# Q and K turned by VectorE blocks and a DRAM round trip instead of TensorE transposes

### What does this kernel compute?

```python
# x (64, 128, 512), ctx_1024 (64, 128, 256); H = 16 heads of D = 128
def xattn(hidden_states, ctx, Wq, Wk, Wv, Wo, gq, gk):
    q = (hidden_states @ Wq).reshape(B, Sq, H, D)
    k = (ctx @ Wk).reshape(B, Skv, H, D)
    v = (ctx @ Wv).reshape(B, Skv, H, D)
    q, k = rmsnorm(q, gq), rmsnorm(k, gk)
    scores = einsum('bqhd,bkhd->bhqk', q, k) / sqrt(D)
    out = einsum('bhqk,bkhd->bqhd', softmax(scores), v)
    return out.reshape(B, Sq, H * D) @ Wo
x = x + xattn(layernorm(x), ctx_1024, Wq, Wk, Wv, Wo, gq, gk)
x = x + moe(layernorm(x), router_w, w1, w2)     # top 2 of 8 experts, silu(gate) * up
```

### What does the change do?

The eight TensorE transposes of Q and K in each unit, and ScalarE's copies around them, are gone. VectorE turns the 32x32 blocks of Q straight from PSUM and of K from SBUF; SyncE writes the turned tile to DRAM and reads it back in four DMAs, one for each group of 32 partitions, in runs of 512 bytes. GpSimd makes K's factor (norm times both gains) and VectorE multiplies K by it. The scores read Q with a step of four elements as their stationary operand. Scores run two units after their projections instead of one, P times V and the output product three instead of two, and the drain of each pass is longer. In pass 2 the router's dot products use another VectorE instruction and are divided over the units otherwise. The double buffers of V become four, and other buffers share room.

```diff
-                DRAIN = 6 if route else 2
+                DRAIN = 7 if route else 4
# SyncE
+                    def send(m, blocks, turned, moved, sent):
+                        wait(sp, turned, m.u + 1)
+                        sp.dma_start(moved[m.s], blocks[:, m.s, :, :, :].rearrange("p j a b -> p (j a b)")
+                                     ).then_inc(sent, 16)
+                    def fetch(m, moved, sent, to, landed):
+                        wait(sp, sent, (m.u + 1) * 16)
+                        by_quadrant = moved[m.s].rearrange("(i c) (j x) -> j c i x", i=4, j=4)
+                        for part in range(4):
+                            sp.dma_start(to[part * 32:part * 32 + 32, m.s, :, :, :].rearrange("p i a b -> p i (a b)"),
+                                         by_quadrant[part]).then_inc(landed[m.s], 16)
+                    def unit(u, it, n):
+                        if there(u, 1):
+                            send(Quad(it, n - 1), q_blocks, q_turned, q_moved, q_sent)
+                            fetch(Quad(it, n - 1), k_moved, k_sent, kT, k_here)
...
+                        if there(u, 1):
+                            fetch(Quad(it, n - 1), q_moved, q_sent, qT, q_here)
+                        if there(u):
+                            send(Quad(it, n), k_blocks, k_turned, k_moved, k_sent)
# TensorE
-                        if there(u, 1):
-                            wait(pe, kt_out, u)
-                            wait(pe, qt_out, u)
-                            wait(pe, exp_done, u - 1)
-                            four(lambda c: pe.matmul(ps_s[:, c], qT[:, c], kT[:, c], start=True, stop=True)
-                                 ).then_inc(s_mm, 1)
+                        if there(u, 3):
+                            wait(pe, pt_out, u - 2)
+                            wait(pe, v_out, u - 2)
+                            wait(pe, o_lo, u - 3)
+                            four(lambda c: pe.matmul(ps_o[:, c], v_sb[:, (n - 3) % VB, c], pT[:, c],
+                                                     start=True, stop=True)).then_inc(o_mm, 1)
+                        if there(u, 2):
+                            m = Quad(it, n - 2)
+                            wait(pe, q_here[m.s], (m.before + 1) * 64)
+                            wait(pe, k_here[m.s], (m.before + 1) * 64)
+                            wait(pe, exp_done, u - 2)
+                            for h in range(4):
+                                mm = pe.matmul(ps_s[:, h * P:(h + 1) * P].rearrange("p (i r) -> p i r", i=4),
+                                               qT[:, m.s, :, :, h].rearrange("p i r -> p (i r)"),
+                                               kT[:, m.s, :, h, :], start=True, stop=True)
+                            mm.then_inc(s_mm, 1)
...
-                            four(lambda c: pe.transpose(ps_kt[:, c], k_sb[:, c], ident[:, :])).then_inc(kt_mm, 1)
...
-                            four(lambda c: pe.transpose(ps_qt[:, c], q_sb[:, c], ident[:, :])).then_inc(qt_mm, 1)
# ScalarE
-                            nc.scalar.activation(q_sb[:, :], ps_q[:, :], ACT.Copy).then_inc(q_out, 1)
-                            nc.scalar.activation(kT[:, :], ps_kt[:, :], ACT.Copy, scale=gqk[:, 2:3]).then_inc(kt_out, 1)
-                            nc.scalar.activation(qT[:, :], ps_qt[:, :], ACT.Copy).then_inc(qt_out, 1)
# VectorE
-                            ins = nc.vector.tensor_tensor_reduce(
-                                out=junk_dve[:, e % (E // 2), :], in0=xn2[:, q.s, :], in1=rw_b[:, e, :], scale=1.0, scalar=0.0,
-                                op0=ALU.mult, op1=ALU.add, accum_out=logits[:, e:e + 1])
+                            ins = nc.vector.scalar_tensor_tensor(
+                                out=junk_dve[:, e % 4, :], in0=xn2[:, q.s, :], scalar=1.0, in1=rw_b[:, e, :],
+                                op0=ALU.mult, op1=ALU.mult, accum_out=logits[:, e:e + 1])
+                    def turn(rows, m, blocks, sent):
+                        wait(dve, sent, (m.u - 1) * 16)
+                        return nc.vector.transpose(blocks, rows.rearrange("p (h j c) -> p h j c", h=4, j=4))
+                        if there(u, 1):
+                            wait(dve, q_sq, u)
+                            m = Quad(it, n - 1)
+                            turn(ps_q[:, :], m, q_blocks[:, m.s, :, :, :].rearrange("p j r h -> p h j r"), q_sent
+                                 ).then_inc(q_turned, 1)
...
+                        if there(u):
+                            wait(dve, k_factor, u + 1)
+                            nc.vector.tensor_tensor(k_sb[:, :], ps_k[:, :], k_sb[:, :], ALU.mult
+                                                    ).then_inc(k_scaled, 1)
+                            wait(dve, k_scaled, u + 1)
+                            m = Quad(it, n)
+                            turn(k_sb[:, :], m, k_blocks[:, m.s, :, :, :].rearrange("p j h r -> p h j r"), k_sent
+                                 ).then_inc(k_turned, 1)
# GpSimd
+                        if there(u):
+                            pool.wait_ge(norm_step, (u + 1) * NORM)
+                            wait(pool, k_turned, u)
+                            nc.gpsimd.tensor_tensor(
+                                heads4(k_sb[:, :]), over_heads(rs[:, 0:4]),
+                                g_rows[:, 2:3, :].broadcast_to([P, 4, P]), ALU.mult).then_inc(k_factor, 1)
```

More of the change, by code:

```diff
@@ L75, in __init__ @@
         self.there = not isinstance(round_, int) or 0 <= self.b < count
+class Quad:
+    def __init__(self, round_, n):
+        self.u, self.s, self.before = round_ * 4 + n, n % 2, round_ * 2 + n // 2
 def heads4(ap):
@@ L113, in build @@
     xT_parts = nc.dram_tensor("xT_parts", (2, T, DIM), F32).ap()
+    q_moved, k_moved = (nc.dram_tensor(f"{n}_moved", (2, P, 512), F32).ap() for n in "qk")
     w1_parts = nc.dram_tensor("w1_parts", (2, E * DIM, I2), F32).ap()
@@ L193, in build @@
             w_raw = sb("w_raw", [P, RAW, DIM])
-            x_in, res_in = sb("x_in", [P, 2, DIM]), sb("res_in", [P, 2, DIM])
-            xn = sb("xn", [P, DIM])
+            rw_b = w_raw
+            assert RAW == E
+            ln_room = sb("ln_room", [P, 4, DIM])
+            x_in, xn, junk_dve = ln_room[:, 0:2, :], ln_room[:, 2, :], ln_room
+            res_in = sb("res_in", [P, 2, DIM])
             xT_h, xT_l = (sb(f"xT_{s}", [P, 2, NXC, P], F32R) for s in "hl")
             cT_h = sb("cT_h", [P, 2, NCC, P], F32R)
[L198 to L201, removed]
+            VB = 4
+            v_sb = sb("v_sb", [P, VB, 512])
+            x_rows = sb("x_rows", [P, 4, DIM])
+            x1, xn2 = x_rows[:, 0:2, :], x_rows[:, 2:4, :]
             c_in = sb("c_in", [P, 2, NCC, P])
             one = sb("one", [P, 1, 1])
-            junk_act = sb("junk_act", [P, 4, P])
+            junk_act = sb("junk_act", [P, 8, P])
             ss = sb("ss", [P, 10])
@@ L211, in build @@
             rs = sb("rs", [P, 10])
-            q_sb, k_sb = sb("q_sb", [P, 512]), sb("k_sb", [P, 512])
-            qT, kT = sb("qT", [P, 512]), sb("kT", [P, 512])
+            k_sb = sb("k_sb", [P, 512])
+            q_blocks, qT = sb("q_blocks", [P, 2, 4, 32, 4]), sb("qT", [P, 2, 4, 32, 4])
+            k_blocks, kT = sb("k_blocks", [P, 2, 4, 4, 32]), sb("kT", [P, 2, 4, 4, 32])
             p_sb, pT = sb("p_sb", [P, 512]), sb("pT", [P, 512])
-            smax, sscale, sbias, den, rden = (sb(n, [P, 4]) for n in ("smax", "sscale", "sbias", "den", "rden"))
+            smax, sbias, den, rden = (sb(n, [P, 4]) for n in ("smax", "sbias", "den", "rden"))
+            sscale = sb("sscale", [P, 2, 4])
             ln1, ln2 = (sb(n, [P, 9]) for n in ("ln1", "ln2"))
-            gqk = sb("gqk", [P, 4])
+            g_rows = sb("g_rows", [P, 3, P])
             logits = sb("logits", [P, E])
@@ L424, in sems @@
                     return [sem(n) for n in names.split()]
[L426 removed]
+                ps_q, ps_k, ps_v, ps_qt, ps_s, ps_pt, ps_o, ps_y = (
                     ctx.enter_context(nc.psum_tensor(f"{n}_{pass_}", [P, 512], F32))
[L428 removed]
+                    for n in ("ps_q", "ps_k", "ps_v", "ps_qt", "ps_s", "ps_pt", "ps_o", "ps_y"))
                 x_here, c_here, res_here = sems("x0 x1"), sems("c0 c1"), sems("res0 res1")
@@ L436, in attention_pass @@
                 w_hi, w_lo = sems("w_hi w_lo")
[L438 to L444, removed]
+                k_mm, v_mm, q_mm, s_mm, pt_mm, o_mm, wo_mm = sems("k_mm v_mm q_mm s_mm pt_mm o_mm wo_mm")
+                k_sq, q_sq, v_out, rs_ln, rs_guess, exp_done, pt_out, o_hi = sems(
+                    "k_sq q_sq v_out rs_ln rs_guess exp_done pt_out o_hi")
+                k_turned, q_turned, k_factor = sems("k_turned q_turned k_factor")
+                q_sent, k_sent = sems("q_sent k_sent")
+                q_here, k_here = (sems(f"{n}0 {n}1") for n in ("q_here", "k_here"))
                 norm_step, max_done, bias_done, k_scaled, rden_done, o_lo = sems(
```

(142 more changed lines are left out.)

157 lines of the change are left out of this document (55 added, 102 removed).

### What does the profiler show before the change?

The page is one execution under the profiler, slowest core; times in us unless marked ns, Lnnn a source line. Parts: engine busy times, 40 slices in busy tenths (PEclk is TensorE's granted clock), DMA queues, the critical chain, the costliest instruction groups (busy, mean ns, idle before and its releaser), DMA issues. The chain is left out here.

```text
span 3974.9 us, 83436 instructions
## 1 busy us (share of the span) xinstructions
PE 3884.6 (98%) x22180; PEld 3379.6 (85%) x22181; DVE 2086.8 (52%) x6804; ACT 2363.0 (59%) x8922; POOL 1143.0 (29%) x1054
## 2 busy tenths in 40 slices
PE   7999999999999997999999999999996999999999
PEld 6888888888888886888888888888885999999998
DVE  4343333333334334777777777777775333333333
ACT  6777777777777776777777777777772222222222
POOL 1222222222222221233233233233232333333333
PEclk9999999999999998999999999999997999999999
DMA  5222222222222223222233223233224655555543
GB/s 166 81 80 91 94 80 82 92 80 80 95 90 80 86 80 121 70 76 77 69 76 82 69 76 77 69 76 82 69 69 131 129 115 120 116 108 110 97 73 54
DMA packets 231568, 354.55 MB, mean 89 GB/s; under 512 B 47439, under 2 KB 92495, under 8 KB 231376
## 3 DMA queue, kind: packets, MB, share of 16 engines
q1 hardware_dynamic: 177728, 286.35, 24.5%
q0 software_dynamic: 34336, 67.28, 9.5%
q10 hardware_dynamic: 19440, 0.15, 0.2%
HBM read 202.78 MB, written 154.55 MB: 90 GB/s over the span
## 5 line engine op out<-in xcount | busy, mean ns | idle before, releaser
L1038 POOL TENSOR_TENSOR p_sb<-p_sb,rden 128x512 f32<-128x512 f32 x256 | 322.2, 1258 | 2159.4 <-DVE rden L978 2159.4
L782 ACT ACTIVATE p_sb<-ps_s,sbias,sscale 128x128 f32<-128x128 f32 x1024 | 454.9, 457 | 52.5 <-DVE sbias L960 52.5
L1007 DVE TENSOR_TENSOR slots<-ps_po,slots 128x512 fp32r<-128x512 f32 x256 | 177.0, 691 | 485.2 <-ACT slots L809 483.1
L865 DVE CUSTOM_DVE_ANT_0 junk_dve<-xn,rw_b 128x512 f32<-128x512 f32 x512 | 425.0, 874 | 2.3
L603 PE MATMUL ps_y<-slots 128*128 128x512 f32 x1024 | 422.1, 412 | 4.2 <-DVE slots L1007 3.5
L603 PE MATMUL ps_q<-slots,xT_h 128*128 128x512 f32 x1024 | 410.9, 401 | 0.0
L605 PE MATMUL ps_y<-slots 128*128 128x512 f32 x1024 | 402.1, 393 | 0.0
L735 ACT ACTIVATE junk_act<-ps_k 128x128 f32<-128x128 f32 x1024 | 268.6, 277 | 222.5 <-PE ps_k L605 222.5
L605 PE MATMUL ps_q<-slots,xT_l 128*128 128x512 f32 x1024 | 400.7, 391 | 0.0
L604 PE MATMUL ps_y<-slots 128*128 128x512 f32 x1024 | 400.2, 391 | 0.0
L604 PE MATMUL ps_q<-slots,xT_h 128*128 128x512 f32 x1024 | 399.8, 390 | 0.0
(11 more groups left out here) (174 smaller groups left out, 10225.0 us busy)
## 6 DMA issues: line engine op xcount, KB each, us to landing
slots<-w_parts SPq DMA_DIRECT2D x64, 352.0 KB, 3.6
x_in<-in_x SPq DMA_DIRECT2D x64, 256.0 KB, 4.2
c_in<-in_ctxT SPq DMA_DIRECT2D x128, 128.0 KB, 3.5
res_in<-in_x SPq DMA_DIRECT2D x64, 256.0 KB, 2.9
xT_parts<-xT_h SPq DMA_DIRECT2D x64, 256.0 KB, 4.3
xT_parts<-xT_l SPq DMA_DIRECT2D x64, 256.0 KB, 4.2
x_half<-x SPq DMA_DIRECT2D x64, 256.0 KB, 3.1
xT_h<-xT_parts SPq DMA_DIRECT2D x64, 256.0 KB, 2.7
```

Source lines behind the costliest of these rows:

```text
L782: ins = nc.scalar.activation(p_sb[:, c], ps_s[:, c], ACT.Exp, bias=sbias[:, h:h + 1], scale=sscale[:, h:h + 1], accum_out=den[:, h:h + 1])
L865: ins = nc.vector.tensor_tensor_reduce(out=junk_dve[:, e % (E // 2), :], in0=xn2[:, q.s, :], in1=rw_b[:, e, :], scale=1.0, scalar=0.0, op0 ...
L1007: nc.vector.tensor_tensor(oT_l[:, :], ps_po[:, :], oT_h[:, :].bitcast(F32), ALU.subtract).then_inc(o_lo, 1)
L1038: nc.gpsimd.tensor_tensor(heads4(p_sb[:, :]), heads4(p_sb[:, :]), over_heads(rden[:, :]), ALU.mult).then_inc(p_scaled, 1)
```

### What were the times without the change?

| | us |
|---|---|
| median of 3 runs (lowest to highest) | 3974.75 (3972.34 to 3974.95) |
| span of the profiled execution | 3974.9 |
| TensorE (PE) busy | 3884.6 (98%) |
| weight loads (PEld) busy | 3379.6 (85%) |
| VectorE (DVE) busy | 2086.8 (52%) |
| ScalarE (ACT) busy | 2363.0 (59%) |
| GpSimd (POOL) busy | 1143.0 (29%) |
| DMA, mean | 89 GB/s, 354.55 MB moved |

### Did it help?

Change in run time: +1.2%.

The kernel after takes 4019.97 us (4018.69 to 4022.37, 4 runs), the one before 3974.85 us (3972.34 to 3975.96, 4 runs). The ratio is 1.0116, with a 95% interval of 1.0101 to 1.013: slower, by 45 us. The profiled execution has a span of 4020.5 us against 3974.9 us.

A forecast was written before the change was run, and what follows sets the result against it. The prediction took TensorE to bound both attention passes, with VectorE in part in pass 2. Its terms were 3975 - 111 (pass 1) - 55 (pass 2) + 12 (drains) = 3821 us, given as 3820 us, range 3730 to 4010 us.

The forecast's parts named there:

- What left TensorE: Both passes: removing the transposes of K and Q saves 0.87 us a unit, 111 us a pass; pass 1 counted in full.
- the sum: Whole kernel: 3975 us before, minus 111 for pass 1, minus 55 for pass 2, plus 12 for drains, gives 3821 us.
- the way to the other side: Both passes: scores cost 0.8 us more and VectorE or a late fetch 0.4 us in each of 256 units; about 4070 us.
- the likeliest case: Whole kernel: 3820 us, with chance 0.70 of being faster by over 0.2%; no added cost for the scores.
- VectorE in pass 2: Pass 2: turns bring VectorE to about 9.9 us a unit, TensorE needs 10.5; VectorE bounds in part, half the gain, 55 us.
- The dot products: VectorE in pass 2: the new ones may be a little shorter than the 0.88 us of the old ones.
- The round trips: Q and K through DRAM: two trips with most of a unit of slack, counted as nothing except 12 us for longer drains.
- the 12 us of the forecast: Ends of the passes: the longer drains add 12 us, the only cost counted in the sum.
- counter-case: Both passes: scores 0.8 us longer plus 0.4 us from VectorE or a late fetch in 256 units, about 4070 us.

### Why was the prediction wrong?

**Outcome and main cause.** The forecast was 3820 us, in a range of 3730 to 4010 us, and faster; the kernel takes 4020 us, 45 us slower than before. The main cause is the stationary operand of the scores, the product of Q and K. Taking every fourth float32 of Q's buffer as weights lengthened a weight load from 192 to 328 ns and the scores of a unit from 0.81 to 1.79 us. That 0.98 us ate the 0.87 us that the removed transposes gave back. With Q read as neighbouring elements (which mixes up its heads), and turns, DMAs and stages as they are, the kernel took 3877 us, inside the forecast's range; the kernel before with nothing but this operand interleaved, by ScalarE's copy, took 4190 us. The rest of the 45 us, 26 us, is the longer filling and draining of the two passes.

**What left TensorE: right.** The forecast took 0.87 us for the transposes of K and Q, and 111 us for pass 1. With Q read densely, the unit of pass 1 fell from 11.58 to 10.68 us, by 0.89 us; 128 times that is 114 us.

**The step that failed: the sum had no term for the scores.** The slower read was named only as part of the way to the other side, "if scores cost 0.8 us more" together with 0.4 us from elsewhere, and left out of the likeliest case; it was 0.98 us of TensorE's time in each of 256 units, about 250 us. The kernel lost 143 us by it (4020 against 3877 us) and not all 250, since pass 2 could not have used the gain (see VectorE, below). Nothing in the trace before showed a stepped stationary operand, so the scores could not be taken over at their old 0.81 us. TensorE's busy share hides this: it stayed at 97 to 98% while what it did changed. The Trainium skill, in "SBUF — State Buffer", section "Door 1: The DMA port swizzle", says that SBUF has 16-byte lines, that full bandwidth needs at least two hits in a line, and counts a step of four float32 as still free. The first two agree with 198 ns for a step of 8 bytes and 328 ns for one of 16; the last does not, and the measured 328 ns decide.

**VectorE in pass 2: right in kind, too small in size.** The forecast had VectorE bound in part and counted half of pass 2's gain, 55 us. With the scores fast, pass 2's unit was 11.42 us against 11.45 before: VectorE's own sum gives back almost all, and the term is about 4 us, not 55. VectorE was put at 9.9 us a unit and was busy for 10.6 us (370 of 400 us in the middle of pass 2). The term was mis-sized above all because both turns were priced at 0.68 us. K's takes 0.71 us, but Q's, written every fourth element, takes 1.11 us; written in runs it takes 0.72 us, the unit 11.08 us and the kernel 3840 us instead of 3877 us. The layernorm's product, in every second unit, went from 0.53 to 1.29 us beside GpSimd's new product for K, 0.38 us a unit in the mean (last section); no run tested what that costs the kernel. The dot products became only a little shorter, 0.83 us against 0.88. In the kernel as changed none of this shows, for its slow scores bring TensorE to 11.52 us a unit.

**The round trips: right in full running, wrong at the ends.** The slack of a unit was enough in the steady part: in the kernel after TensorE waits for Q once there, for 2.9 us. But filling and draining grew by 26 us and not by the 12 us of the forecast: at the start of pass 2 alone TensorE waits 8.04 and 5.03 us for Q from DRAM. With fast scores and the router's dot products halved, Q came late from DRAM in full running too (in pass 2 units of 11.16 us in the mean, 10.65 in the median), which leaves open how much of that is the DMAs and how much the late turn and SyncE's order of issue.

**The range.** It ended at 4010 us, below the sum of known risks. Its own counter-case gave 4070 us. The 19 us by which the units grew and the forecast's 12 us for the drains would give 4006 us, an estimate, just inside; the other 14 us of filling and draining took it past the upper end.

### What carries over to other kernels?

When a change removes work from the bounding engine, price again what stays there and reads or writes another layout: here a stationary operand with a 16-byte step cost 0.98 us a unit and cancelled 0.87 us of removed transposes, while a step of 8 bytes was almost free. Look at the layout on both sides: Q's interleaving was paid once by the writer (0.39 us) and once by the reader (0.98 us). It was not the DMA that asked for it, since K moves in the same runs of 512 bytes with each head in runs of 32; it makes Q's stationary operand one even step. The fast runs here mix up Q's heads, so they show the price of the step and not yet a kernel without it. And look up whether the engine that inherits the work has room in its slowest stage, not in the mean: VectorE had it in pass 1 and none in pass 2.

### What did the runs show of the hardware?

A step of 16 bytes costs in three places: TensorE's weight load goes from 192 to 324 or 328 ns, VectorE's 32x32 turn from 717 to 1106 ns, and ScalarE's copy out of PSUM from 589 to 1082 ns for 128x512 float32. Runs of 32 elements in the moving operand cost nothing: with them, and weights of neighbouring elements, eight score matmuls took 0.82 us against 0.81 us before.

Some VectorE instructions stretch while GpSimd runs a product. In the timeline of the kernel after, VectorE and then GpSimd (start us, us, engine, line, operation, names, shapes, count):

```profile
2006.84 1.55 DVE L908 SCALAR_TENSOR_TENSOR ln_room<-x_rows,w_raw 128x512 f32<-128x512 f32 x1
...
2008.42 0.65 DVE L1041 TENSOR_TENSOR k_sb<-ps_k,k_sb 128x512 f32<-128x512 f32 x1
2009.20 0.71 DVE L988 STREAM_TRANSPOSE k_blocks<-k_sb 128x512 f32<-128x512 f32 x1
...
2010.49 0.68 DVE L908 SCALAR_TENSOR_TENSOR ln_room<-x_rows,w_raw 128x512 f32<-128x512 f32 x1
```

```profile
2006.81 1.04 POOL L1101 TENSOR_TENSOR k_sb<-rs,g_rows 128x512 f32<-128x512 f32 x1 [5.80 <-DVE rs L874]
2008.64 1.04 POOL L1109 TENSOR_TENSOR p_sb<-p_sb,rden 128x512 f32<-128x512 f32 x1 [0.79 <-DVE rden L1038]
```

The dot product that starts with GpSimd's 1.04 us product takes 1.55 us, another 0.68 us. The Trainium skill, in "SBUF — State Buffer", section "Who interferes with whom", says that a VectorE instruction with two SBUF inputs contends with a GpSimd instruction that reads SBUF; the trace agrees, with 0.87 us lost. VectorE's product with one input in PSUM and its turn of K, from SBUF, kept their 0.65 and 0.71 us beside GpSimd's other product. In the kernel before, one dot product a unit was stretched in the same way, to 1.41 or 1.52 us, so that this loss is not new. The layernorm's product (one tensor, shifted and scaled for each row) is new among the stretched. First the kernel before, then the one after, 2000 to 2400 us (busy us, mean ns | idle before):

```profile
L847 DVE TENSOR_SCALAR xn<-x,ln,rs 128x512 f32<-128x512 f32 x18 | 9.6, 533 | 0.0
```

```profile
L888 DVE TENSOR_SCALAR x_rows<-x_rows,ln,rs 128x512 f32<-128x512 f32 x17 | 22.0, 1292 | 0.0
```

In pass 2 of the kernel after, the 62 of these products that run beside GpSimd's product for K take 1.29 us each, and the two of the drain that have no GpSimd product beside them take 0.55 us. They start some 0.03 us behind GpSimd's product, which keeps its 1.04 us. In the kernel before, the layernorm's product started 0.14 to 0.17 us ahead of GpSimd's for P and was not stretched, while GpSimd's then took 1.25 to 1.30 us. So in these traces the one that starts first keeps its time and the other pays.

DMA traffic did not disturb TensorE: at 190 GB/s in pass 1, twice that of before, weight loads with neighbouring elements took 194 ns against 192 ns.
